# Value projection of a split-precision attention with both weight halves in one matmul

**Trace summary.** The page is one execution under the profiler, slowest core; times in us unless marked ns, Lnnn a source line. Parts: engine busy times, 40 slices in busy tenths (PEclk is TensorE's granted clock), DMA queues, the critical chain, the costliest instruction groups (busy, mean ns, idle before and its releaser), DMA issues. The chain is left out here.

```text
span 1976.7 us, 36837 instructions
## 1 busy us (share of the span) xinstructions
PE 1834.0 (93%) x12432; PEld 1635.6 (83%) x12432; DVE 1528.6 (77%) x3421; ACT 1320.6 (67%) x2671; POOL 1162.5 (59%) x852
## 2 busy tenths in 40 slices
PE   5999999999999999999999999985699999997884
PEld 4889989899899898998988989974599999986453
DVE  4788888888888888888888888876666676665845
ACT  2788888888888788888887888873355555452122
POOL 2777877877778777787787787840133323210153
PEclk8999999999999999999999999997799999997997
DMA  3687876887878868888787687860111110107055
GB/s 98 125 149 145 155 141 134 154 141 140 156 142 158 145 127 154 138 158 145 134 158 140 131 157 141 148 122 9 56 43 28 43 47 21 30 14 241 22 136 144
DMA packets 625623, 230.68 MB, mean 117 GB/s; under 512 B 577096, under 2 KB 597544, under 8 KB 625448
## 3 DMA queue, kind: packets, MB, share of 16 engines
q1 hardware_dynamic: 622376, 224.28, 57.3%
q0 software_dynamic: 3072, 4.20, 1.3%
HBM read 33.62 MB, written 10.49 MB: 22 GB/s over the span
## 5 line engine op out<-in xcount | busy, mean ns | idle before, releaser
L526 POOL TENSOR_TENSOR l_halves<-l_probs,l_halves 128x1024 f16<-128x1024 f32 (+7 forms) x384 | 603.5, 1579 | 211.2 <-ACT l_halves L702 208.5
L799 DVE TENSOR_REDUCE l_pT_lo<-l_turned 128x1024 fp32r<-128x1024 f16 (+1 forms) x320 | 349.8, 1107 | 38.0 <-PE PV L627 31.2
L714 ACT ACTIVATE l_pT_hi<-l_turned 128x1024 fp32r<-128x1024 f16 (+1 forms) x320 | 308.5, 970 | 67.0 <-PE PV L627 66.8
L702 ACT ACTIVATE l_halves<-l_probs 128x1024 f16<-128x1024 f32 (+7 forms) x384 | 307.1, 805 | 49.0 <-DMA l_turned<-l_halves 47.0
L625 PE MATMUL PV<-l_pT_hi,l_v_hi 128*128 128x256 f32 (+1 forms) x1152 | 323.7, 281 | 2.4 <-DVE l_a_lo L805 1.6
L626 PE MATMUL PV<-l_pT_lo,l_v_hi 128*128 128x256 f32 (+1 forms) x1152 | 325.4, 282 | 0.0
L627 PE MATMUL PV<-l_pT_hi,l_v_lo 128*128 128x256 f32 (+1 forms) x1152 | 324.5, 282 | 0.0
L777 DVE TENSOR_REDUCE l_part_max<-S 128x1 f32<-128x1024 f32 (+5 forms) x240 | 247.9, 1033 | 58.7 <-PE S L609 38.2
L693 ACT ACTIVATE l_probs<-S,l_neg_max 128x1024 f32<-128x1024 f32 (+5 forms) x240 | 230.0, 959 | 48.9 <-DVE l_neg_max L788 45.2
L1137 POOL TENSOR_TENSOR l_probs<-l_probs,l_row_inv 128x512 f32<-128x512 f32 x64 | 66.5, 1040 | 273.2 <-DVE l_row_inv L1345 273.2
L625 PEld LDWEIGHTS PV<-l_pT_hi,l_v_hi 128*128 128x128 f32 x1152 | 220.7, 192 | 6.9 <-issue 2.1
(11 more groups left out here) (286 smaller groups left out, 5297.2 us busy)
## 6 DMA issues: line engine op xcount, KB each, us to landing
l_swapped<-l_crossed SPq DMA_DIRECT2D x256, 128.0 KB, 2.5
l_swapped<-in_wqkv SPq DMA_DIRECT2D x16, 384.0 KB, 3.3
l_turned<-l_halves SPq DMA_TRANSPOSE x384, 4.3
moe_wgu<-in_w_gu SPq DMA_DIRECT2D x16, 352.0 KB
routed<-moe_zeros SPq DMA_DIRECT2D x8, 512.0 KB, 7.3
l_late_hi<-l_v_hi SPq DMA_DIRECT2D x28, 128.0 KB, 2.3
l_late_lo<-l_v_lo SPq DMA_DIRECT2D x28, 128.0 KB, 2.4
moe_wdown<-in_w_down SPq DMA_DIRECT2D x16, 176.0 KB
```

The lines of the kernel that those rows point to most:

```text
L526: pool.tensor_tensor(halves[:, n % HALVES, 0:m, 1, :], probs[:, n % 3, 0:m * P].rearrange("p (n c) -> p n c", c=P), halves[:, n % HALVES, ...
L702: act.activation(halves[:, n % HALVES, 0:m, 0, :], probs[:, n % 3, 0:m * P].rearrange("p (n c) -> p n c", c=P), ACT.Copy).then_inc(halved_ ...
L714: act.activation(pT_hi[:, CHUNKS.index((j, g)) % 2, 0:m, :], turned[:, SHARES.index((j, g // 2)) % 3, start:start + m, 0, :, :].rearrange( ...
L799: dve.tensor_reduce(pT_lo[:, CHUNKS.index((j, g)) % 2, 0:m, :], turned[:, SHARES.index((j, g // 2)) % 3, start:start + m, 1, :, :].rearran ...
```

**Timings so far.**

| what | before |
|---|---|
| time, median of 3 runs | 1980.93 us (1980.54 to 1981.53) |
| profiled execution: time, span | 1978.98 us, 1976.7 us |
| busy over the span: PE, DVE, ACT, POOL | 1834.0, 1528.6, 1320.6, 1162.5 us |
| mix_low (L805), 120 to 1200 us | 108 calls, 418 ns each |
| negate for i of 8 and more, 120 to 1200 us | L785 209 ns and L788 154 ns, 106 calls each |

**Task.**

```python
q = jnp.einsum('bsd,dnh->bsnh', x, wq)
k = jnp.einsum('bsd,dnh->bsnh', x, wk)
v = jnp.einsum('bsd,dnh->bsnh', x, wv)
q = llama_rope(q)
k = llama_rope(k)
q = q / jnp.sqrt(jnp.asarray(head_dim, q.dtype))
logits = jnp.einsum('bqnh,bknh->bnqk', q, k)
logits = jnp.where(causal[None, None, :, :], logits, -1e+30)
probs = jax.nn.softmax(logits, axis=-1)
attn = jnp.einsum('bnqk,bknh->bqnh', probs, v)
return jnp.einsum('bqnh,nhd->bqd', attn, wo)
```

**Modification.** The high and low halves of the weights lie side by side in one buffer. For each tile and each half of the contraction, one matmul of 256 columns makes x_hi by w_hi and x_hi by w_lo in neighbouring 128-column parts of PSUM, and one of 128 columns adds x_lo by w_hi to the second part. The products of a values step take two banks in place of one. VectorE sums the two parts into a new buffer v_raw in SBUF; ScalarE makes the high half from it and GpSimd, not VectorE, the low half. The root of the softmax scale moves into the cos and sin tables, the maximum comes out negated, and negate becomes one operation for every row. The buffers a_hi and a_lo of the mixed result are single, not double. The mask and the bf16 identity lie in the identity's buffer, which is loaded again after the last scores. The lists of all engines are new.

```diff
-            banks = range(first, first + 1 + (name == "scores" and piece_blocks(*which) > 4))
+            banks = range(first, first + 1 + (name == "values" or name == "scores" and piece_blocks(*which) > 4))
...
-        w_hi, w_lo = sb("w_hi", [P, KT, QKV], F32R), sb("w_lo", [P, KT, QKV], F32R)
+        w_both = sb("w_both", [P, 2, KT, QKV], F32R)
+        w_hi, w_lo = w_both[:, 0, :, :], w_both[:, 1, :, :]
...
+        v_raw = sb("v_raw", [P, 2, 4, HD])
...
-        a_hi, a_lo = sb("a_hi", [P, 2, 2 * P], F32R), sb("a_lo", [P, 2, 2 * P], F32R)
+        a_hi, a_lo = sb("a_hi", [P, 2 * P], F32R), sb("a_lo", [P, 2 * P], F32R)
...
+        def value_products(v):
+
+            b = bank_of["values", (v,)]
+            two = S[:, b:b + 2, :] if b < 4 else TP[:, b - 4:b - 2, :]
+            return two.rearrange("p b c -> p (b c)").rearrange("p (m x c) -> p m x c", m=4, x=2)
...
+            sp.wait_ge(scored, all_of((H0 - 1, 0), 0, "scores"))
+            sp.dma_start(ident[:, :], core.ident_source).then_inc(core.ident_in, 16)
...
+            def values_low(head, v):
+                pool.wait_ge(v_hi_done, due(head, 0, "values_high", v))
+                pool.tensor_tensor(v_lo[:, 4 * v:4 * v + 4, :], v_raw[:, v % 2, :, :],
+                                   v_hi[:, 4 * v:4 * v + 4, :].bitcast(F32), ALU.subtract).then_inc(v_lo_done, 1)
...
-                    parts = [(y, w, k) for k in range(KT) for y, w in ((xT_hi, w_hi), (xT_hi, w_lo), (xT_lo, w_hi))]
-                    for n, (y, w, k) in enumerate(parts):
-                        last = pe.matmul(out[:, m * P:(m + 1) * P], y[:, k, toks], w[:, k, 2 * HD:QKV],
-                                         start=(n == 0), stop=(n == len(parts) - 1))
+                    for k in range(KT):
+                        pe.matmul(out[:, m, :, :], xT_hi[:, k, toks], w_both[:, :, k, 2 * HD:QKV], start=(k == 0), stop=False)
+                        last = pe.matmul(out[:, m, 1, :], xT_lo[:, k, toks], w_hi[:, k, 2 * HD:QKV], start=False, stop=(k == KT - 1))
...
             def values_high(head, v):
-                act.wait_ge(values_out, due(head, 0, "values", v))
+                act.wait_ge(v_sum_done, due(head, 0, "values_sum", v))
...
-                back = int(j < 2)
+                back = int(j == 0)
                 if exists(head, back):
-                    act.wait_ge(pair_out, due(head, back, "out", (j - 2) % PAIRS))
-                act.activation(a_hi[:, j % 2, :], PV[:, 0:2 * P], ACT.Copy).then_inc(a_hi_done, 1)
+                    act.wait_ge(pair_out, due(head, back, "out", (j - 1) % PAIRS))
+                act.activation(a_hi[:, :], PV[:, 0:2 * P], ACT.Copy).then_inc(a_hi_done, 1)
...
+            def values_sum(head, v):
+
+                dve.wait_ge(values_out, due(head, 0, "values", v))
+                which, back = (v - 2) % 4, int(v < 2)
+                if exists(head, back):
+                    dve.wait_ge(v_lo_done, due(head, back, "values_low", which))
+                products = value_products(v)
+                dve.tensor_reduce(v_raw[:, v % 2, :, :], products.rearrange("p m x c -> p m c x"), AX.X,
+                                  ALU.add).then_inc(v_sum_done, 1)
...
-                dve.tensor_reduce(part_max[:, i, p:p + 1], scores_of(i, p), AX.X, ALU.max).then_inc(part_max_done, 1)
+                dve.tensor_reduce(part_max[:, i, p:p + 1], scores_of(i, p), AX.X, ALU.max, negate=True).then_inc(part_max_done, 1)
...
-                    dve.tensor_scalar(row_max[:, i:i + 1], part_max[:, i, 0:1], part_max[:, i, 1:2], -SCALE0,
-                                      ALU.max, ALU.mult).then_inc(row_max_done, 1)
-                    dve.wait_ge(row_max_done, at(head[0], 8, 8 * head[1] + i - 7))
-                    dve.tensor_scalar(neg_max[:, i:i + 1], row_max[:, i:i + 1], LIFT, None, ALU.add).then_inc(neg_max_done, 1)
+                    dve.tensor_scalar(neg_max[:, i:i + 1], part_max[:, i, 0:1], part_max[:, i, 1:2], LIFT, ALU.min, ALU.add).then_inc(neg_max_done, 1)
```

The new list of TensorE:

```diff
+    scores8.0:2 out0:5 scores8.1:4 scores9.0:0 scores9.1:6 mix2.0 out1:5 mix2.1 values3:2 scores10.0:4 scores10.1:3
+    scores11.0:0 scores11.1:6 out2:2 mix3.0 scores12.0:4 scores12.1:2 mix3.1 scores13.0:0 project0.1:6+ mix4.0 out3:4
+    scores13.1:2 mix4.1 mix4.2 scores14.0:5 project0.0:4+ scores14.1:0 out4:3 project1.1:2+ mix5.0 mix5.1
+    scores15.0:5 mix5.2 scores15.1:0 project1.0:4+ project2.1:3+ mix6.0 mix6.1 out5:5 scores0.0:6+ scores1.0:2+
+    scores2.0:1+ scores3.0:0+ project2.0:5+ mix6.2 mix6.3 project3.1:4+ project3.0:6+ out6:2 mix7.0 mix7.1 values0:0+
+    mix7.2 mix7.3 scores4.0:0+ scores5.0:2+ out7:5 mix0.0+ scores6.0:0+ scores7.0:2+ values1:4+ values2:0+ mix1.0+"""
```

More of the change, by code:

```diff
@@ L217, in _ @@
                 return
-            if source is not None:
-                pe.wait_ge(core.ident_in, 16)
+            pe.wait_ge(core.ident_in, 16 if source is not None else 32)
             for g in range(PAIRS):
@@ L243 @@
 TENSOR_ORDER = """
[L244 to L248, removed]
@@ L263 @@
-VECTOR_ORDER = """
[L264 to L273, removed]
@@ L274 @@
-POOL_ORDER = """
[L275 to L279, removed]
+    scores8.0:2 out0:5 scores8.1:4 scores9.0:0 scores9.1:6 mix2.0 out1:5 mix2.1 values3:2 scores10.0:4 scores10.1:3
@@ new lines @@
+SCALAR_ORDER = """
+    halve_high7.0 mix_high1 widen_high2.0 widen_high2.1 values_high2 upper3.1 exponent8.0 exponent8.1 halve_high8.0
+    upper3.0 halve_high8.1 exponent9.0 mix_high2 halve_high9.0 exponent9.1 values_high3 halve_high9.1 widen_high3.0
+    widen_high3.1 exponent10.0 exponent10.1 halve_high10.0 exponent11.0 halve_high10.1 halve_high11.0 exponent11.1
+    mix_high3 widen_high4.0 exponent12.0 exponent12.1 widen_high4.1 halve_high11.1 widen_high4.2 halve_high12.0
+    exponent13.0 mix_high4 halve_high13.0 exponent13.1 widen_high5.0 halve_high12.1 widen_high5.1 halve_high13.1
+    exponent14.0 widen_high5.2 exponent14.1 halve_high14.0 widen_high6.0 halve_high14.1 mix_high5 upper0.1+ upper0.0+
+    widen_high6.1 exponent15.0 halve_high15.0 exponent15.1 halve_high15.1 widen_high6.2 widen_high6.3 exponent0.0+
+    exponent1.0+ halve_high0.0+ halve_high1.0+ mix_high6 upper1.1+ widen_high7.0 exponent2.0+ widen_high7.1
+    halve_high2.0+ exponent3.0+ halve_high3.0+ upper1.0+ widen_high7.2 widen_high7.3 upper2.1+ values_high0+
+    widen_high0.0+ mix_high7 widen_high1.0+ exponent4.0+ halve_high4.0+ exponent5.0+ halve_high5.0+ upper2.0+
+    mix_high0+ exponent6.0+ halve_high6.0+ exponent7.0+ values_high1+"""
@@ new lines @@
+VECTOR_ORDER = """
+    values_sum2 widen_low2.0 maximum8.0 maximum8.1 negate8 mix_low1 accumulate0 widen_low2.1 maximum9.0 maximum9.1
+    negate9 accumulate1 values_sum3 mix_low2 maximum10.0 maximum10.1 widen_low3.0 negate10 maximum11.0 maximum11.1
+    accumulate2 negate11 widen_low3.1 maximum12.0 maximum12.1 widen_low4.0 mix_low3 negate12 widen_low4.1 maximum13.0
+    widen_low4.2 multiply0.1+ maximum13.1 negate13 accumulate3 widen_low5.0 maximum14.0 mix_low4 multiply0.0+
+    maximum14.1 negate14 widen_low5.1 accumulate4 widen_low5.2 maximum15.0 widen_low6.0 widen_low6.1 mix_low5
+    maximum15.1 negate15 multiply1.1+ widen_low6.2 accumulate5 maximum0.0+ multiply1.0+ maximum1.0+ negate0+
+    widen_low6.3 negate1+ maximum2.0+ maximum3.0+ negate2+ negate3+ widen_low7.0 mix_low6 widen_low7.1 multiply2.1+
+    accumulate6 widen_low7.2 widen_low7.3 values_sum0+ multiply2.0+ widen_low0.0+ widen_low1.0+ maximum4.0+ negate4+
+    mix_low7 maximum5.0+ negate5+ multiply3.1+ accumulate7 maximum6.0+ negate6+ mix_low0+ maximum7.0+ negate7+
+    values_sum1+ multiply3.0+"""
@@ new lines @@
+POOL_ORDER = """
+    values_low1 rotate3.1 rotate3.0 halve_low7.0 lower3.1 halve_low8.0 lower3.0 halve_low8.1 halve_low9.0
+    halve_low9.1 split+ halve_low10.0 halve_low10.1 halve_low11.0 values_low2 halve_low11.1 halve_low12.0 values_low3
+    halve_low13.0 halve_low12.1 rotate0.1+ halve_low13.1 rotate0.0+ halve_low14.0 halve_low14.1 lower0.1+ lower0.0+
+    halve_low15.0 halve_low15.1 rotate1.1+ halve_low0.0+ halve_low1.0+ lower1.1+ rotate1.0+ halve_low2.0+
+    halve_low3.0+ lower1.0+ rotate2.1+ values_low0+ lower2.1+ rotate2.0+ split_out+ halve_low4.0+ halve_low5.0+
+    lower2.0+ halve_low6.0+"""
@@ L280 @@
 QUEUE_ORDER = """
-    turn7.0 turn8.0 load_out turn9.0 turn8.1 turn9.1 turn10.0 turn11.0 turn10.1 turn11.1 swap0.1+ turn12.0 swap0.0+
-    turn13.0 turn12.1 turn13.1 swap1.1+ turn14.0 swap1.0+ turn15.0 turn14.1 turn15.1 turn0.0+ swap2.1+ swap2.0+
-    turn1.0+ turn2.0+ turn3.0+ swap3.1+ turn4.0+ swap3.0+ turn5.0+ load+ turn6.0+"""
+    swap3.0 turn6.0 load turn7.0 turn8.0 turn8.1 turn9.0 turn9.1 turn10.0 turn11.0 turn10.1 turn11.1 swap0.1+
+    turn12.0 turn13.0 swap0.0+ turn12.1 turn13.1 turn14.0 turn14.1 swap1.1+ turn15.0 swap1.0+ turn15.1 turn0.0+
@@ L286, in steps_of @@
+    turn1.0+ swap2.1+ turn2.0+ turn3.0+ swap2.0+ load_out+ turn4.0+ turn5.0+ swap3.1+"""
 def steps_of(order):
@@ L301 @@
 LIFT = 15.0 * math.log(2.0)
```

(76 more changed lines are left out.)

14 lines of the change are left out of this document (removed).

**Outcome.** The edit saved 2.5% of the run time.

| | before | changed |
|---|---|---|
| median | 1980.74 us (1976.49 to 1981.53, 4 runs) | 1929.2 us (1925.18 to 1933.23, 4 runs) |
| profiled execution: time, span | 1978.98 us, 1976.7 us | 1933.23 us, 1931.2 us |
| busy over the span: PE, DVE, ACT, POOL | 1834.0, 1528.6, 1320.6, 1162.5 us | 1785.3, 1530.3, 1313.7, 1241.9 us |
| PE instructions | 12432 | 11920 |

The kernel became faster: ratio 0.975, 95% interval 0.9732 to 0.9767, or 51.5 us between the medians.

A forecast was written before the change was run, and what follows sets the result against it. The prediction took TensorE as the limit in the first attention's sixteen heads, busy 1072.06 of 1080 us. Saving 53 us and giving back about 14 made 39 to 40 us gained, 1941 us, with a range of 1925 to 1968 us.

The forecast's parts named there:

- What a matmul costs: Value projection on TensorE: 96 matmuls at 0.112 us become 32 at 0.120 plus 32 at 0.112, 10.7 to 7.4 us a head.
- The load on the other engines: First attention's heads: VectorE stays near 68.5 us a head, GpSimd goes from 62.0 to 67.2, both under TensorE's 76.7.
- The sum of 1024 elements: VectorE's values step: four reductions at 1.03 us replace four subtractions at 0.683 us, adding 1.4 us.
- The time given back: First attention's heads: TensorE's idle time grows from 0.6 to about 1.5 us a head, giving back some 14 us.
- less slack on VectorE and GpSimd: First attention's heads: both engines at 88 to 90% leave less slack, a reason given for TensorE's added idle time.
- the single buffer for the mixed result: First attention's heads: it couples the engines more tightly, a reason given for TensorE idling about 1.5 us a head.
- The step that failed: Sum over sixteen heads: 53 us saved on TensorE minus about 14 given back, so 39 to 40 us gained.

**Why the prediction was right, and where it was not.**

The prediction was 1941 us, 1925 to 1968; the kernel took 1929.2 us, so the direction and the range held, while the gain was 51.5 us and not 39 to 40.

**The main cause.** TensorE's shorter value projection makes the gain: with three matmuls of 128 columns put back in the changed kernel and all else left, it took 1969.67 us against 1929.2, 40.5 of the 51.5 us. In the steady heads it is all of the gain, 80.07 us a head with it undone, 80.12 before, 77.55 with it.

**What a matmul costs.** The prediction took TensorE as the limit of the heads, busy for 1072.06 of 1080 us, and costed a values step by the distance between starts: 0.112 us for 128 columns, 0.120 for 256, so 10.7 us a head becomes 7.4. The distances in the trace add up to 10.85 and 7.40 us a head. This step held. A busy time of 0.28 us per matmul, as the groups give, would have overstated the cost more than twofold. What is paid for is the number of matmuls, each with its own weight load, and not their columns: with only 128 columns in each of the 64 (the product of x's low half left out), the kernel took 1927.46 us. The runs don't separate a matmul from its load. The Trainium skill's page "TensorE: Matmul & The Clock Gate", section "LDWEIGHTS (loading the stationary operand)", gives a load as its columns divided by 1.2 ns, by which 128 columns would take an estimated 107 ns; the trace is near it, with loads 0.11 to 0.12 us apart.

**The load on the other engines.** The prediction held that VectorE and GpSimd would stay under TensorE, at 68.5 and 67.2 us a head. They did: over the fourteen steady heads VectorE is busy for 68.6 us a head and GpSimd for 67.0, of 77.55. One term was misread. The sum of 1024 elements was priced at 1.03 us, but that figure is a mean over maxima of six sizes; one of 1024 elements took 1.22 us before the change, and so did the sum. VectorE's four sums thus add 2.2 us a head and not 1.4. That cost no time, as the sum's length is off the path: with a copy of 512 elements in its place the kernel took 1930.7 us, and with the rows' maxima negated in two operations again 1930.79. GpSimd's part was not tried by itself; in the changed kernel TensorE waited 0.8 us of 1080 for it.

**The time given back.** The prediction let TensorE's idle time grow from 0.6 to 1.5 us a head. It grew to 12.4 us in 1080, 0.9 us a head. But a head became only 2.57 us shorter for 3.45 us of value matmuls saved, so 0.9 us a head did come back, the amount that was guessed. A third of it (0.3) shows as idle time. The rest is in wider starts between the other matmuls, whose records overlap, so that busy time does not show it: their distances add up to 70.15 us a head, with 69.27 before and 69.37 with three matmuls put back in the changed kernel. The page "Perfetto Trace Analysis" of the Trainium skill, section "Identifying the Most-Contended Engine", says that matmul occupancy does not tell how close one is to the roofline and names, beside the share of peak arithmetic, the weight load's busy share. In this trace the matmuls' busy time fell by 2.89 us a head and the loads' by 3.35, which is nearer to the 3.45 of work removed. That the amount was met is in part luck, as neither reason that the prediction gave for it, less slack on VectorE and GpSimd and the single buffer for the mixed result, is shown. With VectorE's sum nearly halved a steady head still took 77.39 us. The single buffer was not undone. It leaves a wait on ScalarE, which stood 38.0 us in 14 pieces for the output projection of the pair before. What the trace shows on TensorE is that 7.9 of its 12.4 us of idle time are for VectorE's low half of the mixed result, once a head; whether the single buffer or the order makes that late is open.

**The step that failed.** The forecast was one net amount, 3.3 us saved less 0.9 given back, for each of 16 heads, 39 us in all. The fourteen steady heads brought 36.0 us, 2.57 each where it had 2.4. The larger part of the miss is at the first and the last head, for which the sum had no term of their own: it gave them 4.8 us, and they brought 11.7. Together that is 47.7 us at the last mixed result of the attention in the profiled executions; the other 4 of the 51.5 us between the medians are in no mark. With three matmuls put back, the rest of the change gained 2.6 us at the two ends, so by these single traces most of the 11.7 needs the paired matmul too; what in the rest of the change takes part was not tried. That kernel's median lay 10.1 us under the kernel before (1969.67 for 1979.75), with steady heads unchanged. Where these 10 us come from stays open: its profiled execution was 9.4 us slower than its median and does not show them.

**What the prediction passed over.** It took for granted that TensorE's freed time reaches the end. In the kernel before, the same cut of TensorE's work (one of three products left out, 64 matmuls) brought only 19.5 us, 1.17 us a head of 3.43: TensorE idled 31.6 us from 120 to 1200 us, where it had idled 7.9, among others for exponents that free a bank and for the low parts of q and k. In the changed kernel, from three matmuls put back to one of three products left out, the cut brought 42.2 us. So some 23 us of the gain need both the cut and the rest of the change. The lists by themselves aren't that part: put into the kernel before with this cut, with the low half of the values still on VectorE, they made it 2004.49 us. There VectorE stood 118.8 us for ScalarE's high half of the values, and TensorE 46.4 us for what VectorE had late. That the sum frees VectorE from that wait fits both runs, but no run shows it by itself; which of the other changes also take part stays open.

**What to carry to other kernels.**

Cost a run of matmuls by the distance between their starts, form by form, and look for matmuls of 128 columns that share a stationary operand: put side by side in one of 256 they save a load and a matmul, 0.10 us here (0.232 for 0.336), even if another engine must then add the two parts. Take the price of an operation from rows of its own size: a mean over several sizes made the added sum look 0.2 us cheaper than it was. When work is taken off an engine that is 99% busy, the other engines, here at 78 to 85%, need not follow: the old fixed order kept two thirds of the saving here, so try order and handoffs anew together. In a fixed order, put a step where it needs only an engine that is already done; a step that waits for a second engine holds back all behind it, as the 118.8 us of VectorE's waits show.

**What the runs showed of the hardware that was not expected.**

- A pair of matmuls of 256 and 128 columns in the granted clock of 1.00 starts at uneven distances, 0.17 and 0.06 us, while the weight loads start evenly, 0.11 to 0.12 us apart; 128 and 256 columns with their own load cost 0.112 and 0.120 us.
- A VectorE sum of neighbouring 128-column parts in PSUM, 1024 elements read and 512 written, took 1222 ns, the same as a maximum over 1024 contiguous elements to a single one (1212 to 1220 ns): the strided read and the 512 results cost nothing extra here.
- GpSimd's subtraction of 512 elements a partition from SBUF took 1294 ns against 683 ns for the same on VectorE with one operand in PSUM.
